# Two bias rows made once, and added by GpSimd instead of a product per tile

## What was changed

The two bias products are made once, with the same 125 rows each, copied from the bank to SBUF by ScalarE, and GpSimd adds the one to `xn * rst` and the other to `acc`. The products per tile are left out. The row addition of VectorE becomes a plain addition. The two sums of the masks get semaphores of their own in place of the shared chain.

```diff
+    plan.add(("bias", 1), work)
     for t in range(NT):
         plan_attention(PAIRS - 1, t)
         plan_gnn(("att", t))
+    plan.add(("bias", 0), work)
...
# GpSimd, after its last gather
+            gp.wait_ge(ld["xn"], 32 * 3)
+            evacuated(gp, ("bias", 1))
+            for t in range(NT):
+                link(nc.gpsimd.tensor_scalar(xn[:, t, :], xn[:, t, :], rst[:, 0, t:t + 1], None, ALU.mult))
+                nc.gpsimd.tensor_tensor(xn[:, t, :], xn[:, t, :], bpb[:, :], ALU.add).then_inc(rows_biased, 1)
             filled(gp, ("attT", 0))
...
             for g in range(3):
                 rstd_by_stats(3, g)
+            gp.wait_ge(ld["acc"], 32)
+            evacuated(gp, ("bias", 0))
+            for t in range(NT):
+                nc.gpsimd.tensor_tensor(acc[:, t, :], acc[:, t, :], b2b[:, :], ALU.add).then_inc(acc_biased, 1)
             for g in range(3):
                 rstd_by_stats(4, g)
...
# ScalarE
+            bank = filled(sc, ("bias", 1))
+            read_out(nc.scalar.copy(bpb[:, :], bank[0:T, :]), ("bias", 1))
             for t in range(NT):
                 gnn(("att", t))
+            bank = filled(sc, ("bias", 0))
+            read_out(nc.scalar.copy(b2b[:, :], bank[0:T, :]), ("bias", 0))
...
# VectorE, masks
-                link(nc.vector.tensor_tensor(oh_sum[:, h, :, :], oh[:, b:b + 3, :], oh[:, b + 3:b + 6, :], ALU.add))
-                link(nc.vector.tensor_tensor(oh_sum[:, h, 0, :], oh_sum[:, h, 0, :], oh_sum[:, h, 1, :], ALU.add))
+                nc.vector.tensor_tensor(oh_sum[:, h, :, :], oh[:, b:b + 3, :], oh[:, b + 3:b + 6, :],
+                                        ALU.add).then_inc(sum_part[h], 1)
+                ve.reg_add(part[h], part[h], 1)
+                ve.wait_ge(sum_part[h], part[h])
+                nc.vector.tensor_tensor(oh_sum[:, h, 0, :], oh_sum[:, h, 0, :], oh_sum[:, h, 1, :],
+                                        ALU.add).then_inc(sum_part[h], 1)
+                ve.reg_add(part[h], part[h], 1)
+                ve.wait_ge(sum_part[h], part[h])
...
# VectorE, projection
-            ve.wait_ge(ld["xn"], 32 * 3)
...
-                    read_out(nc.vector.scalar_tensor_tensor(out=xn[:, t, :], in0=xn[:, t, :], scalar=rst[:, 0, t:t + 1],
-                                                            in1=bank[0:T, :], op0=ALU.mult, op1=ALU.add), ("proj", t))
+                    ve.wait_ge(rows_biased, t + 1)
+                    read_out(nc.vector.tensor_tensor(xn[:, t, :], bank[0:T, :], xn[:, t, :], ALU.add), ("proj", t))
...
# VectorE, MLP
-                        ve.wait_ge(ld["acc"], 32)
+                        ve.wait_ge(acc_biased, NT)
...
# TensorE
+            def bias_on_rows(j):
+
+                bank = begin(("bias", j))
+                nc.tensor.matmul(bank[0:T, :], pick[:, j, :], bhl[:, :], start=True, stop=True
+                                 ).then_inc(psum_filled, 1)
+
+            pe.wait_ge(bias_rows, 1)
+            bias_on_rows(1)
             for t in range(NT):
                 attend(PAIRS - 1, t)
                 gnn(("att", t))
+            bias_on_rows(0)
...
-                    nc.tensor.matmul(bank[0:T, :], pick[:, 1, :], bhl[:, :], start=True, stop=False)
...
-                        nc.tensor.matmul(bank[0:T, :], pick[:, 0, :], bhl[:, :], start=True, stop=False)
```

More of the change, by code:

```diff
@@ L274, in build @@
     o_late = o_q + up(MC * GC * 4)
-    assert o_late + 1088 <= o_q + ROWS
+    o_bp = o_late + 1088
+    assert o_bp + D * 4 <= o_q + ROWS
+    bpb = at("bpb", [T, D], F32, o_bp)
+    b2b = at("b2b", [T, D], F32, o_kv)
     gf = at("gf", [128, MC, GC], F32, o_q)
@@ L401, in build @@
         oh_ready = [sem(f"oh_ready{h}") for h in range(HALVES)]
+        sum_part = [sem(f"sum_part{h}") for h in range(HALVES)]
         sum_ready = [sem(f"sum_ready{h}") for h in range(HALVES)]
@@ L422, in build @@
         max_ready = sem("max_ready")
+        rows_biased = sem("rows_biased")
+        acc_biased = sem("acc_biased")
         acc_x2 = sem("acc_x2")
@@ L1026, in _ @@
             turn = [ve.alloc_register(f"dve_turn{h}") for h in range(HALVES)]
-            for r in turn:
+            part = [ve.alloc_register(f"dve_part{h}") for h in range(HALVES)]
+            for r in (*turn, *part):
                 ve.reg_mov(r, 0)
@@ L1488, in _ @@
                 gnn(("att", t))
+            bias_on_rows(0)
             pe.wait_ge(wp_split, 1)
-            pe.wait_ge(bias_rows, 1)
             for t in range(NT + 1):
@@ L1504, in _ @@
                     bank = begin(("proj", t - 1))
-                    nc.tensor.matmul(bank[0:T, :], pick[:, 1, :], bhl[:, :], start=True, stop=False)
                     split_product(bank[0:T, :], [(atth[:, (t - 1) % 2, c, :], attl[:, (t - 1) % 2, c, :], wph[:, c, :],
-                                                  wpl[:, c, :]) for c in range(C)], False).then_inc(psum_filled, 1)
+                                                  wpl[:, c, :]) for c in range(C)]).then_inc(psum_filled, 1)
                     gnn(("proj", t - 1))
@@ L1526, in _ @@
                             ins = split_product(bank[0:T, :], [(gh[:, m, r], gl[:, m, r], w2h[:, w], w2l[:, w])],
-                                                False, m == MC - 1)
+                                                m == 0, m == MC - 1)
                         ins.then_inc(psum_filled, 1)
```

## The program it belongs to

```python
xn = _layernorm(x)
x1 = x + gnn(xn) + mix(xn)

# in mix
x = x + attn @ Wproj + bproj
h2 = layernorm(x, g2, be2)
mlp = gelu(h2 @ W1 + b1) @ W2 + b2
return x + mlp

# last
return x1 + sel_by_bin(layernorm(x1), W)
```

## Baseline

| | us |
|---|---|
| median of 3 runs | 613.09 (612.8 to 615.55) |
| profiled execution: its own time / its span | 613.48 / 611.6 |
| busy: TensorE / VectorE / ScalarE / GpSimd | 553.7 / 332.3 / 203.0 / 248.3 |
| 372 to 411 (projection): TensorE / VectorE / GpSimd busy of 39.0 | 36.45 / 26.73 / 5.60 |
| 411 to 434 (first up): TensorE / VectorE / GpSimd busy of 23.0 | 23.00 / 17.01 / 1.38 |
| 434 to 459 (first down): TensorE / VectorE / GpSimd busy of 25.0 | 25.00 / 9.07 / 0.00 |
| GpSimd, TENSOR_TENSOR of 128x256 float32 (L610) | 0.733 |
| VectorE, `acc` plus a bank, 125x512 (L1234) | 0.69 |

### One profiled run, no edit

The page is one execution under the profiler, slowest core; times in us unless marked ns, Lnnn a source line. Parts: engine busy times, 40 slices in busy tenths (PEclk is TensorE's granted clock), DMA queues, the critical chain, the costliest instruction groups (busy, mean ns, idle before and its releaser), DMA issues.

```text
span 611.6 us, 8651 instructions
## 1 busy us (share of the span) xinstructions
PE 553.7 (91%) x3050; PEld 432.0 (71%) x3050; DVE 332.3 (54%) x676; ACT 203.0 (33%) x381; POOL 248.3 (41%) x312
## 2 busy tenths in 40 slices
PE   2679999999999999999998999989999999519994
PEld 1568778877878687877796788878888889314441
DVE  6993747666565556565566644776716415231110
ACT  1881135433443234341344212554402504001110
POOL 4306664757565566565565401110001001044771
PEclk9989999999999999999999999999999999858997
DMA  8385565656665656565699600046000344693651
GB/s 229 109 310 158 169 180 179 169 177 176 190 184 160 188 163 170 163 180 170 192 276 358 191 19 5 0 165 142 2 1 0 111 162 146 240 321 105 192 177 49
DMA packets 35946, 96.03 MB, mean 157 GB/s; under 512 B 5166, under 2 KB 5406, under 8 KB 35778
## 3 DMA queue, kind: packets, MB, share of 16 engines
q0 software_dynamic: 17520, 56.58, 31.5%
q1 hardware_dynamic: 18383, 38.89, 20.5%
HBM read 82.64 MB, written 13.65 MB: 157 GB/s over the span
## 4 chain that ended last, share of the span: by engine, by line
PE 52%; DMA 3%; issue 3%; DVE 2%; POOL 1%; ACT 1%; POOLq 0%; DVEq 0%; SPq 0%; ACTq 0%
PE bank L1321 24%; PE bank L1313 16%; PE bank L1362 5%; PE bank L1329 3%; PE bank L1439 2%; DMA ring<-x_rows,idx 2%; DMA ys<-y_rows,token 1%; POOL ring L632 1%; PE bank L1505 0%; DMA y_rows<-hn 0%; PE bank L1521 0%; DVE attl L1170 0%; ACT hn L713 0%; DVE x L1190 0%; ACT ering L818 0%
## 5 line engine op out<-in xcount | busy, mean ns | idle before, releaser
L632 POOL DMA_INDIRECT ring<-x_rows,idx x180 | 179.7, 998 | 69.6 <-issue 45.1
L818 ACT ACTIVATE ering<-bank,nmax 125x256 f32<-125x256 f32 x160 | 62.7, 475 | 94.7 <-DVE nmax L1134 38.3
L1362 PE MATMUL bank<-ring,oh 125*125 125x512 f16 x360 | 83.0, 380 | 1.6 <-DMA ring<-x_rows,idx 1.5
L1362 PEld LDWEIGHTS bank<-ring,oh 125*125 125x125 f16 x360 | 48.2, 136 | 30.1 <-issue 2.9
L1134 DVE TENSOR_REDUCE nmax<-bank 125x2 f32<-125x512 f32 x80 | 51.5, 685 | 27.9 <-PE bank L1313 27.7
L667 POOL TENSOR_SCALAR tmp<-mv 125x4 f32<-125x4 f32 (+1 forms) x6 | 1.5, 249 | 143.5 <-DVE mv L899 109.0
L1313 PE MATMUL bank<-fw,yT 128*128 x104 | 48.8, 615 | 0.9 <-issue 0.9
L1439 PE MATMUL bank<-v,ering 125*128 125x65 f32 x320 | 41.9, 274 | 0.7 <-ACT ering L818 0.7
L1439 PEld LDWEIGHTS bank<-v,ering 125*128 125x128 f32 x320 | 39.0, 192 | 1.1 <-issue 1.0
L1313 PE MATMUL bank<-kv,eqT 128*125 128x65 f32 x320 | 38.8, 268 | 0.0
L1313 PEld LDWEIGHTS bank<-kv,eqT 128*125 128x125 f32 x320 | 37.8, 189 | 0.6 <-issue 0.5
(11 more groups left out here) (226 smaller groups left out, 1181.3 us busy)
## 6 DMA issues: line engine op xcount, KB each, us to landing
fw<-in_L_ffn_W SPq DMA_DIRECT2D x3, 1024.0 KB, 8.2
fw<-in_L_ffn_W SPq DMA_DIRECT2D x1, 3072.0 KB, 14.3
ring<-x_rows,idx POOLq DMA_INDIRECT x180, 3.7
gst<-in_x SPq DMA_DIRECT2D x10, 224.0 KB
acc_kept<-gst SPq DMA_DIRECT2D x10, 224.0 KB
acc<-acc_kept SPq DMA_DIRECT2D x1, 2240.0 KB
wqk<-in_L_mix_Wqkv SPq DMA_DIRECT2D x1, 2048.0 KB, 10.4
w1s<-in_L_mix_W SPq DMA_DIRECT2D x1, 2048.0 KB, 30.6
```

The costliest lines, as they stand in the source:

```text
L632: gp.indirect_dma_start(out=ring[:, b, :].bitcast(F32), out_offset=None, in_=d_x16, in_offset=bass.IndirectOffsetOnAxis(ap=idx[:, b:b + 1] ...
L818: e = nc.scalar.activation(ering[:, 2 * (t % 2) + w, i * NF:(i + 1) * NF], bank[0:T, i * NF:(i + 1) * NF], ACT.Exp, bias=nmax[:, g % 4, i: ...
L1362: nc.tensor.matmul(P[AGG][0:T, :], oh[:, b, :], ring[0:T, b, k * D:(k + 1) * D], start=opens and k == 0, stop=False, skip_group_check=True)
```

## Timing with the edit

Slower: a run takes 1.1% more time than it did.

| us | before | after |
|---|---|---|
| median | 612.94 (612.77 to 615.55, 4 runs) | 620.64 (618.63 to 622.25, 4 runs) |
| profiled execution: own time / span | 613.48 / 611.6 | 621.24 / 619.5 |
| busy: TensorE / VectorE / GpSimd | 553.7 / 332.3 / 248.3 | 551.7 / 341.8 / 293.5 |

The kernel became slower: ratio 1.0114, 95% interval 1.0073 to 1.0155. TensorE did less (2.0 us of busy time), yet the span grew by 7.9 us.

What follows compares the result with a forecast made beforehand. The prediction took TensorE to set the pace almost everywhere the change acts. Gains of 2.5 + 1.7 - 0.75 = 3.45 us, less 0.4 us for GpSimd's additions, gave 610.1 us, range 608.0 to 613.2.

Steps and rivals of the forecast that it cites:

- what GpSimd's new additions may cost VectorE while it splits the MLP's weights: MLP weight splits on VectorE, with almost no slack: 0.4 us taken off the gain for GpSimd's new additions.
- GpSimd has the time: GpSimd idles 22.4 us before its constants, 14.1 after; x work estimated at 2.2 us per tile, ahead of the projection's need.
- The strongest way to the other side: GpSimd takes twice as long beside VectorE, second norm's statistics at 400 not 389, TensorE waits about 6 us: 616 us.
- The gains: Bias products left out: 2.5 us in the down stage, 1.7 in the projection, less 0.75 new on the path: 3.45.
- 2.5 forecast for all ten: Down stage: eight bias products at 0.23 us and two at 0.31, about 2.5 us, all taken as gained.
- 1.7 less 0.75: Projection gains 1.7 us; a product before the last attention costs 0.3, a later first split some 0.45.
- VectorE to be full in tiles 4 to 7: Projection tiles 4 to 7: row additions 3.45 us apart without idle time; only the shorter addition counts, about 0.2 us in all.
- The last tile: Last projection tile: its bias product comes after its wait, so leaving it out gains another 0.3 us.

## Looking back

### Why the prediction was wrong

I forecast 610.1 us (my terms come to 610.04), 608.0 to 613.2; it is 620.64.

**The main cause, and the step that failed.** The prediction took off 0.4 us "for what GpSimd's new additions may cost VectorE while it splits the MLP's weights". That term was mis-sized, and no row stood behind it: it is about 12 us. By the profiles before and after it is 11.7 (9.14 more from the last row addition to the first down product, 2.59 more in the first down tile); with the additions moved behind VectorE's splits, the stretch from the last head pair's `kv` to VectorE's last `acc` addition took 164.96 us instead of 177.07, 12.1 less. GpSimd's ten additions to `acc` start when `acc` has landed (422.37), in the middle of VectorE's splits of the gelu rows and of W2 for the first MLP group. From there ten operations of VectorE needed 16.30 us (422.83 to 439.13); with the additions moved the same ten needed 6.25 (421.34 to 427.59), 10.05 less. W2 had no such slack. Timeline of the kernel before, VectorE and TensorE: the splits at their old durations, the last one done at 433.80, 0.74 us ahead of the first product that needs it.

```profile
423.58 0.69 DVE L1220 CAST w2h<-w2s 128x1024 fp32r<-128x1024 f32 x1
424.31 1.23 DVE L1221 TENSOR_TENSOR w2l<-w2s,w2h 128x1024 fp32r<-128x1024 f32 x1
425.45 0.41 DVE L1213 CAST gh<-gf 128x500 fp32r<-128x500 f32 x1
425.89 0.68 DVE L1214 TENSOR_TENSOR gl<-gf,gh 128x500 fp32r<-128x500 f32 x1
...
432.58 1.22 DVE L1221 TENSOR_TENSOR w2l<-w2s,w2h 128x1024 fp32r<-128x1024 f32 x1
...
434.54 0.39 PE L1321 MATMUL bank<-w2h,gh 128*125 128x512 f32 x1
```

In the changed kernel TensorE waited 9.43 us for the last part of W2, and then ran its first 12 down products at a granted clock of 0.50, 5.28 us where the kernel before needed 2.81. Moving the additions of `acc`, and nothing else, took the kernel from 620.64 to 607.9 us (from 1.0114 to 0.9932 of the kernel before, interval 0.9894 to 0.997), with the wait gone. With the additions where the change has them, but `bproj` again a product per tile, one run took 618.89 us and TensorE waited 9.3 us for W2.

**How the collision works.** Each of the ten operations was about 1 us longer; one addition of GpSimd takes 1.26 us where it meets nothing, 1.63 on average here (16.29 for ten). Ten operations of either engine end in the same 16.3 us, so the engines seem to wait for each other in turn, though they overlap in part: apart they take 12.59 and 6.25 us, 18.84 together. With ten fills of a free block, which write SBUF and do not read it, in place of the additions the subtractions of two SBUF tensors stayed at 0.68 and 1.23 us. The Trainium skill says it in "SBUF — State Buffer", section "Who interferes with whom": VectorE and GpSimd share a pair of SBUF ports, and a VectorE instruction with two SBUF inputs contends with a GpSimd instruction that reads SBUF, not with one that only writes. The traces agree: 1.67 us beside additions, 0.68 beside fills. The same section has copies in a two-port mode contend with GpSimd as well; here a copy took 1.51 us beside additions and 0.55 to 0.73 beside fills, instead of 0.41. In which mode these copies ran no run shows.

**It could be read from the trace before.** In one place of the kernel before, GpSimd's small operations meet the same splits, and are longer on their side: the second operation of the statistics takes 0.65 us, where it takes 0.23 elsewhere. Timeline of the kernel before, VectorE and GpSimd:

```profile
461.32 0.39 DVE L1213 CAST gh<-gf 128x500 fp32r<-128x500 f32 x1
461.75 0.68 DVE L1214 TENSOR_TENSOR gl<-gf,gh 128x500 fp32r<-128x500 f32 x1
...
461.87 0.65 POOL L668 TENSOR_SCALAR tmp<-mv 125x4 f32<-125x4 f32 x1
```

It ends at 462.52, just after the subtraction (462.43). These rows show that the two meet, not what it costs VectorE, which kept 0.39 and 0.68 us here. The prediction named the meeting, but took its price from no row.

**"GpSimd has the time": true for x, with other numbers.** The estimate was 2.2 us for a tile's two operations; it was 2.9 (29.0 us for ten tiles, 359.26 to 388.30). The estimate was a slip: at 0.733 us for 256 elements two operations on 512 come to 2.93 us. They are not equal, though: the multiplication takes 1.57 us and the addition 1.26. Each row block was still ready ahead of its use. VectorE's operations there read a bank or one SBUF tensor, and beside GpSimd they kept their durations (0.69, 0.69, 0.68 us). With this work on x alone, and `b2` again a product per down tile, the kernel took 611.78 us, ratio 0.9987 (0.995 to 1.0024).

**The strongest way to the other side named the wrong place.** I feared GpSimd at half speed in the projection and TensorE's wait for normed rows. That wait exists: GpSimd's first statistics began at 391.29 instead of 389.06, and TensorE waited 1.15 us for the normed rows. The 9.43 us came in the MLP. Timeline of TensorE after:

```profile
396.98 1.93 PE L1356 MATMUL bank<-ident,hn 125*128 125x125 f32 x16 [1.15 <-ACT hn L730]
```

**The gains were sized well in sum, in part by luck.** With the additions moved, the stretch from `kv` to the last `acc` addition was 4.0 us shorter than before (168.98 to 164.96), against the 3.45 us that the prediction added up before it took off 0.4. From the first to the last `acc` addition the change saves 2.03 us, plus one product ahead of the first tile, against 2.5 forecast for all ten. The projection gives 1.97 us less 0.36 us at its start, against 1.7 less 0.75. The prediction took VectorE to be full in tiles 4 to 7, so that only the shorter addition counts, but tiles 4 and 5 gained about 0.24 us each: their additions came 3.20 instead of 3.45 us apart. VectorE was not full there: before, the last product of tile 5 ended at 393.93, just ahead of its row addition at 393.97. The last tile gave 0.05 us instead of 0.3. The luck is a bank, told next.

**A side gain that nobody ordered.** In the kernel before, TensorE waited 1.37 us ahead of the eighth projection tile (its timeline):

```profile
400.89 0.47 PE L1505 MATMUL bank<-bhl,pick 128*125 128x512 f32 x1 [1.37 <-DVE attl L1170]
```

By the plan this tile got the bank (0) in which the transposes of the ninth tile lay, and VectorE read them only from 400.07 to 400.74. The new products shift the rotation by one or two banks; the plan of the change gives those transposes bank 2, and the wait is gone. It is gone as well with GpSimd's additions to `acc` alone, which shift by one bank and keep the product in each projection tile. This 1.37 us offsets the 1.15 us for the later statistics; the prediction had neither in its sum.

### What to carry to other kernels

That GpSimd is idle does not make work on it free: look at what VectorE runs in the same microseconds. If those are operations between SBUF tensors on the way to TensorE, put GpSimd's work where VectorE reads PSUM or waits; here one more wait on GpSimd, until VectorE's splits were done, was worth some 12 us. And count a TensorE wait together with the time at the lower clock that follows it.

### What the runs showed of the hardware

- GpSimd's 125x512 float32 addition took 1.26 us alone; beside VectorE's splits ten took 16.29 us, and each VectorE operation grew by about 1 us, whatever its own length (0.41 to 1.51, 1.23 to 2.19).
- GpSimd's multiplication by a value per partition took 1.57 us for the same block, longer than the addition of two tensors.
- Ten fills of 125x512 float32 took 6.67 us, with 0.14 to 0.32 us more for each VectorE copy beside them and nothing more for a subtraction (0.68 and 1.23 us).
- VectorE's operations on a bank or on one SBUF tensor kept their durations beside GpSimd's multiplications and additions (0.69, 0.69, 0.68 us).
- After 9.43 us without a product TensorE's granted clock was 0.50 for about 5 us of work: 12 products took 5.28 us instead of 2.81, 2.5 us lost on top of the wait.
